# Probabilities of an attention slot transposed by one transposing DMA instead of by TensorE and VectorE, in an eight-core transformer block

### What is the reference?

```python
def _bitlinear(x, w):                      # ternary weights, 8-bit activations
    xq = _act_quant(x); wq = _weight_quant(w)
    return jnp.einsum('bnc,oc->bno', xq, wq)
# attention: B=4, N=2048, C=2048, 16 heads of 128
qkv = _bitlinear(xn, w_qkv).reshape(B, N, 3, H, D)
attn = jnp.einsum('bnhd,bmhd->bhnm', q, k) * SCALE
attn = jax.nn.softmax(jnp.where(causal, attn, NEG), axis=-1)
out = jnp.einsum('bhnm,bmhd->bnhd', attn, v).reshape(B, N, C)
# result: x + _bitlinear(out, w_proj) + FFN(xn), d_ff = 8192, exact gelu
```

### What was edited?

The exponentials of slot `sg` are turned by one transposing DMA from SyncE, which reads `pr` and writes `pT`. It waits for the exponentials and for the product that last read this `pT` buffer. The transposes of TensorE, the PSUM area `tp` in use, and the copies of VectorE go. The product with the values and the reuse of `pr` now wait for that DMA. SyncE's weight loads are placed between the transposing DMAs in program order: a load stands ahead of the transposing DMA in six of the 16 slots of a group (positions 1, 4, 6, 9, 12 and 14; tiles 0, 5 and 4 of either head).

```diff
@@ SyncE
+            def turn_probs(sg):
+                n = nblk(slot_of(sg)[2])
+                s.wait_ge(a_exp.sem, a_exp.at(sg))
+                if sg >= 2:
+                    s.wait_ge(p_o.sem, p_o.at(sg - 2))
+                s.dma_start_transpose(out=bass.AP(pT[sg % 2], 0, [[2048, P], [P, n], [1, P]]),
+                                      in_=pr[sg % 2][:, 0:n * P]).then_inc(tr_p.sem(sg), 16)
-            for n in range(3, NA):
-                load_piece(n)
-            for n in range(NA, NA + 7):
-                load_piece(n)
-            s.wait_ge(p_u.sem, p_u.at((7, 19)))
-            ...
-            for n in range(NA + 7, NA + 88):
+            for n in range(3, 12):
                 load_piece(n)
+            for sg in range(NSLOT):
+                g, s_ = divmod(sg, 16)
+                if g < 7 and s_ % 4 != 3 and (s_ - s_ // 4) % 2 == 1:
+                    n = 12 + 6 * g + (s_ - s_ // 4) // 2
+                    if n < NA + 7:
+                        load_piece(n)
+                if sg == 112:
+                    load_piece(NA + 6)
+                    s.wait_ge(p_u.sem, p_u.at((7, 19)))
+                    ...
+                if g == 7 and s_ % 2 == 1:
+                    load_piece(NA + 7 + s_ // 2)
+                turn_probs(sg)
+            for n in range(NA + 15, NA + 88):
+                load_piece(n)
@@ VectorE
-            def pT_copy(sg, b):
-                gr, hd, i = slot_of(sg)
-                nb_ = min(8, nblk(i) - 8 * b) * P
-                v.wait_ge(p_t.sem, p_t.at((sg, b)))
-                if b == 0 and sg >= 2:
-                    v.wait_ge(p_o.sem, p_o.at(sg - 2))
-                v.tensor_copy(pT[sg % 2][:, b * 1024:b * 1024 + nb_], tp[:, 0:nb_]).then_inc(
-                    v_pT.sem, v_pT.up((sg, b)))
-                if sg >= 2 and nblk(slot_of(sg - 2)[2]) > 8:
-                    pT_copy(sg - 2, 1)
-                    pT_copy(sg - 1, 0)
@@ ScalarE, exponent(sg)
-                    a.wait_ge(p_t.sem, p_t.at((sg - 2, 1 if nblk(slot_of(sg - 2)[2]) > 8 else 0)))
+                    a.wait_ge(tr_p.sem(sg - 2), tr_p.full(sg - 2))
@@ TensorE
-            def probs_t(sg, b):
-                ...
-                for q in range(8 * b, min(nblk(i), 8 * b + 8)):
-                    m = te.transpose(tp[:, (q - 8 * b) * P:(q - 8 * b + 1) * P],
-                                     pr[sg % 2][:, q * P:(q + 1) * P], idb[:, :])
-                m.then_inc(p_t.sem, p_t.up((sg, b)))
             def attn_v(sg):
-                te.wait_ge(v_pT.sem, v_pT.at((sg, 1 if n > 8 else 0)))
+                te.wait_ge(tr_p.sem(sg), tr_p.full(sg))
-                if 1 <= sg <= NSLOT:
-                    probs_t(sg - 1, 0)
                 if sg >= 2:
                     attn_v(sg - 2)
-                if 1 <= sg <= NSLOT and nblk(slot_of(sg - 1)[2]) > 8:
-                    probs_t(sg - 1, 1)
```

More of the change, by code:

```diff
@@ L328, in build_once @@
     st_out = ring("st_out", 8)
+    tr_p = ring("tr_p", 2)
     v_small = sig("v_small")
@@ L336, in build_once @@
     v_nb = sig("v_nb")
-    v_pT = sig("v_pT")
     v_z = sig("v_z")
@@ L360, in build_once @@
     p_s = sig("p_s")
-    p_t = sig("p_t")
     p_o = sig("p_o")
@@ L406, in load_piece @@
                 s.dma_start(out=ws[stage(n)][:, :], in_=piece_src(n)).then_inc(ld_w.sem(stage(n)), 16)
-            for n in range(3, NA):
-                load_piece(n)
-            for n in range(NA, NA + 7):
-                load_piece(n)
-            s.wait_ge(p_u.sem, p_u.at((7, 19)))
[L413 to L416, removed]
-            for n in range(NA + 7, NA + 88):
+            def turn_probs(sg):
[6 more added lines that the diff above has]
+            for n in range(3, 12):
+                load_piece(n)
+            for sg in range(NSLOT):
[7 more added lines that the diff above has]
+                    s.wait_ge(p_u.sem, p_u.at((7, 19)))
+                    s.wait_ge(st_xf.sem(6), st_xf.full(6))
+                    s.wait_ge(st_xf.sem(7), st_xf.full(7))
+                    for t in range(NT):
+                        s.dma_start(out=xf[t][:, :], in_=xf_d[t, :, :]).then_inc(ld_xf.sem(t), 16)
+                if g == 7 and s_ % 2 == 1:
+                    load_piece(NA + 7 + s_ // 2)
+                turn_probs(sg)
+            for n in range(NA + 15, NA + 88):
                 load_piece(n)
```

### What did one profiled run look like?

The page is one execution under the profiler, slowest core; times in us unless marked ns, Lnnn a source line. Parts: engine busy times, 40 slices in busy tenths (PEclk is TensorE's granted clock), DMA queues, the critical chain, the costliest instruction groups (busy, mean ns, idle before and its releaser), DMA issues.

```text
span 2137.8 us, 36008 instructions; the slowest of 8 cores (2126.3 to 2137.8 us)
## 1 busy us (share of the span) xinstructions
PE 1879.8 (88%) x11992; PEld 1051.2 (49%) x11992; DVE 1368.4 (64%) x2238; ACT 1079.9 (51%) x1629; POOL 371.6 (17%) x528
## 2 busy tenths in 40 slices
PE   0320799999999999999889999999899999999997
PEld 0220365756666665757444444444355444444443
DVE  3881746555555555555768999878877496556551
ACT  4987236767666776766565666654288600000000
POOL 0100001011110101110002222222111155233240
PEclk9665899999999999999999999999999999999999
DMA  9999546776777776776537777775699687566531
GB/s 310 326 324 323 174 150 224 260 272 234 273 258 255 249 268 247 267 263 217 209 103 247 265 273 272 274 261 204 208 303 290 201 269 242 189 221 200 203 134 40
DMA packets 84981, 507.93 MB, mean 238 GB/s; under 512 B 11968, under 2 KB 12224, under 8 KB 33984
## 3 DMA queue, kind: packets, MB, share of 16 engines
q1 hardware_dynamic: 35712, 252.89, 34.8%
q0 software_dynamic: 44480, 235.96, 31.3%
q10 hardware_dynamic: 4608, 16.78, 2.8%
HBM read 463.63 MB, written 41.94 MB: 236 GB/s over the span
## 4 chain that ended last, share of the span: by engine, by line
PE 76%; DMA 9%; DVE 6%; issue 5%; ACT 4%; ACTq 0%; DVEq 0%; SPq 0%; POOL 0%; POOLq 0%
PE bk L1486 21%; PE bk L1379 17%; PE ac L1303 9%; PE ac L1289 8%; DMA ws<-wa 8%; PE bk L1462 5%; PE ac L1296 4%; PE tp L1344 3%; PE op L1357 3%; PE sp L1320 2%; PE ac L1379 2%; PE bt L1436 1%; DVE mx L771 1%; DMA ss<-w 1%; ACT ws L1033 1%
## 5 line engine op out<-in xcount | busy, mean ns | idle before, releaser
L1486 PE MATMUL bk<-w2q,hqT 128*128 128x512 fp8e4 x2048 | 450.4, 381 | 5.1 <-DVE ao L1016 5.1
L1379 PE MATMUL bk<-wr,xf 128*128 128x512 fp8e4 x1792 | 388.5, 379 | 0.0
L1486 PEld LDWEIGHTS bk<-w2q,hqT 128*128 128x128 bf16 x2048 | 200.8, 98 | 251.2 <-issue 16.4
L1033 ACT ACTIVATE ss<-ss 128x2048 f32<-128x2048 f32 x144 | 274.7, 1909 | 24.5 <-DMA ss<-wa 14.5
L1111 ACT ACTIVATE pr<-sp,nb,qs 128x2048 bf16<-128x2048 f32 (+7 forms) x128 | 167.9, 1312 | 224.6 <-DVE nb L774 224.5
L1379 PEld LDWEIGHTS bk<-wr,xf 128*128 128x128 bf16 x1792 | 175.1, 98 | 209.1 <-issue 0.2
L604 DVE TENSOR_SCALAR wi<-ws,wsc 128x1024 int32<-128x1024 f32 x176 | 166.9, 948 | 124.8 <-PE bk L1486 122.6
L1303 PE MATMUL ac<-wq,xqT 128*128 128x256 bf16 x2048 | 233.0, 274 | 4.8 <-ACT qT L1095 3.1
L1289 PE MATMUL ac<-xqT,wq 128*128 128x512 bf16 x1024 | 232.8, 382 | 4.5 <-DVE wq L608 4.4
L771 DVE TENSOR_REDUCE mx<-sp 128x1 f32<-128x2048 f32 (+7 forms) x128 | 173.6, 1356 | 72.2 <-PE sp L1321 71.5
L1303 PEld LDWEIGHTS ac<-wq,xqT 128*128 128x128 bf16 x2048 | 199.1, 98 | 29.0 <-issue 5.6
(11 more groups left out here) (156 smaller groups left out, 2367.8 us busy)
## 6 DMA issues: line engine op xcount, KB each, us to landing
ws<-w SPq DMA_DIRECT2D x128, 1024.0 KB, 6.3
ss<-w POOLq DMA_DIRECT2D x110, 1024.0 KB, 7.4
ws<-wa SPq DMA_DIRECT2D x75, 1024.0 KB, 8.7
ss<-wa SPq DMA_DIRECT2D x18, 1024.0 KB, 14.0
sz<-w POOLq DMA_DIRECT2D x18, 1024.0 KB, 7.7
ss<-wp POOLq DMA_DIRECT2D x16, 1024.0 KB, 7.3
h_d<-hr POOLq DMA_DIRECT2D x128, 128.0 KB, 5.3
ws<-wp SPq DMA_DIRECT2D x16, 1024.0 KB, 7.0
```

The source lines that it names most:

```text
L1033: a.activation(buf[:, :], buf[:, :], AF.Abs, accum_out=cs[:, n:n + 1]).then_inc(a_sum.sem, a_sum.up(n))
L1379: m = te.matmul(acc[:, :], xf[t][:, cc * P:(cc + 1) * P], wr[f % 2][:, cc * 512:(cc + 1) * 512], start=(cc == 0), stop=(cc == CC - 1))
L1486: m = te.matmul(bk[t][:, :], hqT[q][t][:, (fc % 16) * P:(fc % 16 + 1) * P], w2q[n % 8][:, e * 512:(e + 1) * 512], start=(fc == 0), stop=(f ...
```

### How long did it take before?

| | |
|---|---|
| time, median of 3 | 2142.51 us (2142.01 to 2145.15) |
| span of the profiled execution, slowest core | 2137.8 us (8 cores: 2126.3 to 2137.8) |
| TensorE busy | 1879.8 us (88%) |
| VectorE busy | 1368.4 us (64%) |
| ScalarE busy | 1079.9 us (51%) |
| DMA, mean over the span | 238 GB/s |

### What happened to the run time?

Change in run time: +14.7%.

The change made the kernel slower: 2464.78 us in the median of five executions against 2142.01 us, 323 us more. In three of the five (2461.27, 2526.42 and 2589.43 us) the cores of one half of the chip took longer, at a lower clock, than those of the other, so the ratio is taken from the two others, 2448.38 and 2464.78 us: 1.147 (95% interval 1.143 to 1.152). The profiled execution has a span of 2446.8 us, 309.0 us above the one before. TensorE's idle time in it, the span less the busy time, rose from 258.0 to 565.8 us, which is all of the difference but 1 us.

The account below looks back on a forecast made before the run. TensorE was taken to bound the kernel from 310 to 1120 us; 128 us of waits against 70 us won, less some overlap, made about 40 us net loss, so 2180 us, 8 times in 10 between 2085 and 2340.

Parts of the forecast that it names:

- TensorE bounds the slots, and up to 70 us can come back: From 310 to 1120 us TensorE is busy 97.7 of 100 us; removing transposes (61 us) and copies (9 us) returns at most 70 us.
- A part is lost, as was forecast: In the slots, the next scores also wait for the exponentials, so part of the 61 us of transposes becomes that wait.
- The transposing DMA lands in 4 to 9 us, and the mean wait is 1 us a slot, 128 us: Before the values product: landing estimated from a store's 8.8 us, some 5 to 6 us left; 128 us lost over 128 slots.
- Behind its own queue's load it comes 2 to 4 us late: In six slots of 16 the transposing DMA stands behind a 1 MB load, 7.3 us to landing, and comes 2 to 4 us late.
- The other side of the forecast: DMA lands in 3 to 4 us beside loads, TensorE never waits, some 45 us stay, 2098 us; faster by over 0.2%: 0.40.

### Why was the prediction wrong?

The main cause, with its number: the transposing DMA moves its data in packets of 256 bytes and shares the 16 DMA engines with loads of 1 MB, and beside them it is late by up to 30 us. TensorE waited 319.4 us for it. With those loads shrunk to 8 KB and nothing else changed, the wait was 46.3 us and the kernel took 2135.6 us, not 2464.8. Of the 319.4 us, 224 stand in the 42 slots (six of 16, in seven of the eight groups) in which a load of SyncE's own goes just ahead of the transposing DMA.

**TensorE bounds the slots, and up to 70 us can come back: this held.** The forecast had 61 us of transposes and 9 us of copies in the chain, 0.55 us for each of 128 slots. With the loads shrunk in both kernels, a group of 16 slots took 93 us with the transposing DMA and 100 us without, 0.44 us a slot. A part is lost, as was forecast, since TensorE now comes to the next scores before the exponentials are out: with the shrunk loads it waited 22.9 us for them between 400 and 1000 us, before the change 8.2 us. The loads themselves cost the kernel before nothing (2137.1 us with them shrunk, 2137.0 us as it was).

**The transposing DMA lands in 4 to 9 us, and the mean wait is 1 us a slot, 128 us: this is the step that failed.** The median, 8.2 us, was inside. The price was taken from a median of stores that ran beside the same loads, and TensorE, which takes its instructions in order, waits out the tail: landings reached 33.5 us, and 47 waits made up 319.4 us, 2.5 us a slot. In the 42 slots behind a load of the same queue it was 5.3 us a slot; in the other 70 of the first seven groups it was 1.1 us, which is the forecast's figure. The direction was right, though it was given a chance of 0.53, little more than a coin's; the size was 323 us where 40 us was forecast.

**Behind its own queue's load it comes 2 to 4 us late: about right in the median, but not all of it.** There it landed in 11.7 us in the median, elsewhere in 8.4 us. What the forecast missed is what GpSimd's loads add. With SyncE's loads shrunk and GpSimd's as they were, the kernel still took 2304 us, and landings still reached 33.3 us. With GpSimd's shrunk and SyncE's as they were it took 2164 us, with landings up to 17.7 us, and the wait behind SyncE's loads fell from 224 to 40 us. The partner that hurts most is the other queue, and it hurts most in the slots where the own queue's load has already made the DMA late.

**What the 323 us consist of.** Three kernels, each with a DMA at the same point of SyncE's program, behind the same waits and with the same bytes, make a ladder. Each step is the difference of single runs or of runs some 16 us apart, so its last digit is not to be trusted:

- an ordinary copy in packets of up to 4 KB took 2212 us, 75 us above the kernel before (2137 us on that chip): the wait for a DMA in that place of the queue (110.2 us, 85 of them in the 42 slots behind a load of SyncE's own), less what TensorE gets back;
- an ordinary copy in packets of 256 bytes took 2326 us, 114 us more: the small packets, alone and beside large ones;
- the transposing DMA took 2465 us, 138 us more (122 us in its faster run): the transposing, its longer issue on SyncE included (1.9 us in the median against 0.6 us).

The Trainium skill, "DMA: Bandwidth & Descriptors", section "Queues, rings and completion order", states that a DMA engine serves its queues in turn, a packet at a time, where a packet is typically some 9 to 17 descriptors. The 114 us would fit that, but the profile's records do not show a turn of one for one: in the stretches of 1 us in which at least 20 packets of GpSimd's data and none of SyncE's loads started, 119 packets of 256 bytes of the ordinary copy started beside 40 of GpSimd's. That the small packets are held up shows in these rows of that copy: the issue of one took 8.83 us (0.96 us was the longest with large packets), and TensorE waited 12.00 us for the one before it:

```profile
706.59 8.83 SPq L412 DMA_DIRECT2D pT<-pr  x1
...
719.92 1.44 PE L1348 MATMUL op<-vv,pT 128*128 128x128 bf16 x12 [12.00 <-DMA pT<-pr]
```

With each load of `ss` given as two DMAs in runs of 1 KB, recorded as packets of 4 KB in place of 8 KB, nothing got faster that could be measured (2449.15 against 2448.38 us). And a part of the 114 us is the small packets' own: where no load of SyncE's was just ahead, a copy of 512 KB landed in 4.2 us in small packets and in 2.9 us in large ones. So taking turns is argued and not shown as the mechanism of this part.

The last step is shown by exchange: same packets, same queue, only the transposing gone. Beside another queue's data the two together moved 209 GB/s with the transposing DMA and 317 GB/s with the ordinary one. What inside the DMA engines or their way into SBUF holds the packets up isn't shown by any run. The Trainium skill, "Advanced Engine Details and Errata", section "X-Bar Transpose (TRN2)", has transposing DMAs as fast as ordinary ones. Undisturbed, this case agrees: with the loads shrunk, 2 blocks landed in 2.3 us and 16 in 4.3 us in the median over the slots of the middle groups, and the copy in equal packets landed in 4.2 us in the median for 16 blocks, in slots with no load of SyncE's just ahead. Beside loads it doesn't, and there the measurement decides: landings up to 33.5 us against 18.0 us of the copy.

**What the forecast left out altogether: the clock.** Where TensorE stood still for up to 26 us, its granted clock went down, to 0.85 in the mean from 400 to 1000 us, between its levels of 1.2 and 2.4 GHz; before, it was at 1.00. The projections, the same matmuls in both, were busy 583.4 us before (232.8 + 233.0 + 117.6) and 633.0 us after (256.9 + 252.5 + 123.6):

```profile
L1293 PE MATMUL ac<-xqT,wq 128*128 128x512 bf16 x1024 | 256.9, 410 | 3.6 <-DVE wq L624 3.5
L1307 PE MATMUL ac<-wq,xqT 128*128 128x256 bf16 x2048 | 252.5, 287 | 3.1 <-ACT qT L1099 3.1
L1300 PE MATMUL ac<-xqT,wq 128*128 128x512 bf16 x512 | 123.6, 397 | 3.9 <-DVE kT L776 3.9
```

That is 50 us, and the products with the values took 12 us more (100.6 against 89.0 us). TensorE's busy time stayed at 1881.0 us (1879.8 us before), although 97.2 us of transposes had left its program; these 62 us are the larger part of the reason.

**The other side of the forecast** had the transposing DMA landing in 3 to 4 us even beside the loads, and 2098 us. It lands so fast only without them, and even then the time was 2135.6 us against 2137.1 us of the kernel before with the same loads shrunk. The 35 us won in five groups went again: 21 of them in the two groups in which the loads were full, 5 by a later start of the slots, and 8 between the last exponentials and the last product, which waits for its DMA too.

### What carries over to other kernels?

A DMA that takes the place of on-chip work is priced by its landing beside the traffic that is already there, and by the tail, since every engine with a fixed order waits out the longest. Its place behind another load of the same queue is part of that price: the copies in large packets landed in 2.9 us at 512 KB with no load just ahead and in 9.9 us at 64 KB behind one. No run here put the transposing DMA ahead of those loads or on a queue without loads, so what that would give back is open. A kernel that streams weights at 250 GB/s in packets of 8 KB is a bad place for a DMA in packets of 256 bytes, and a worse one for a transposing DMA, though by itself it is as quick as a copy in equal packets. To learn which part hurts, put an ordinary copy with equal and then with large packets in its place, and shrink the loads of one queue at a time; the kernel before with the same loads shrunk is the control that makes those runs readable.

### What did the runs show of the hardware that was not expected?

- The hold-up goes both ways. While two transposing DMAs were in flight the core moved mostly 20 to 60 GB/s for some 14 us with its DMA engines counted as busy for the most part, and GpSimd's two loads of 1 MB took 25.0 us in the median. A high DMA share with a low byte rate is its mark: 0.97 at 209 GB/s, against 0.80 at 290 GB/s with the copy in large packets.
- The issue of a transposing DMA on SyncE took 1.2 to 14.0 us (1.9 us in the median), and that of the copy in packets of 256 bytes up to 8.8 us, so the load behind it in SyncE's program could not be issued before: in the stretch above, two transposing DMAs took from 779.99 to 797.61 us to issue, and the next load of `ws` was issued at 797.71 us.
- With the loads shrunk, the transposing DMA landed in 2.3 us for 2 blocks and 4.3 us for 16 in the median. So 14 more blocks, 458,752 bytes, cost 2.0 us, an estimate of 229 GB/s in packets of 256 bytes.
